# A probability tile's split and turn after the next tile's row maximum, q' of the next batch first, padded keys, another order of the setup

### What does this kernel compute?

```python
x = layernorm(x, gamma_media, beta_media)            # (8, 1601, 512)
latents = layernorm(latents, gamma_lat, beta_lat)    # (8, 64, 512)
kv = jnp.concatenate((x, latents * kv_gate), axis=1)
q = (latents @ Wq).reshape(b, n, HEADS, DIM_HEAD)
k = (kv @ Wk).reshape(b, f + n, HEADS, DIM_HEAD)
v = (kv @ Wv).reshape(b, f + n, HEADS, DIM_HEAD)
sim = jnp.einsum('bqhd,bkhd->bhqk', q * SCALE, k)
sim = sim - jax.lax.stop_gradient(jnp.max(sim, axis=-1, keepdims=True))
sim = jnp.where(valid_full[:, None, None, :], sim, NEG_INF)
attn = jax.nn.softmax(sim, axis=-1)
out = jnp.einsum('bhqk,bkhd->bqhd', attn, v).reshape(b, n, HEADS * DIM_HEAD)
return out @ Wout
```

### Which lines change?

- VectorE's order in a batch: a probability tile's low half and turn come after the next tile's four chunk maxima and row maximum, where they stood between those chunk maxima before. The statistics of the next media start at tile 0, the rest is spread otherwise, and the low half of u comes ahead of the media's halves and turns.
- TensorE: q' of the next batch ahead of the first attend pass, where it followed its first quarter.
- GpSimd: q of a batch in 16 operations (tile by tile) where it was 4; the second part of the media's rstd after the sends of tile 3.
- The keys of a batch are padded to 13 * 128 = 1664 (before 1632), so the last chunk is one product of 384 columns, where it was one of 256 and one of 96.
- Setup: other banks for the transposes, the gated latents from VectorE, all media statistics ahead of the first halves, halves of the weights in one step less, another interleaving of the media tiles.

```diff
-    KP = FULL * P + REM32
+    KP = MT * P
-    PARTS = [range(0, 6), range(6, 13)]
+    HALF = 6
+    PARTS = [range(0, 5), range(5, 13)]
...
             def queries(b):
-                for h in range(2):
-                    for i in range(2):
-                        last = pool.tensor_scalar(qnow[b % 2][h][:, :, NQ * i:NQ * i + NQ], qT[h][:, :, b * NQ:(b + 1) * NQ],
-                                                  head_of[:, i:i + 1], None, ALU.mult)
+                for t in range(NT):
+                    if b == 0:
+                        pool.wait_ge(s_lpl, t + 1)
+                    for h in range(2):
+                        for i in range(2):
+                            last = pool.tensor_scalar(qnow[b % 2][h][:, t, NQ * i:NQ * i + NQ], qT[h][:, t, b * NQ:(b + 1) * NQ],
+                                                      head_of[:, i:i + 1], None, ALU.mult)
                 last.then_inc(s_qn, 1)
...
-            pool.wait_ge(s_lpl, NT)
             queries(0)
...
                 if b < B - 1:
                     media_rstd(b + 1, 0)
-                    media_rstd(b + 1, 1)
                 send_probs(pool, s_pu, b, 3, UPPER)
                 if b < B - 1:
+                    media_rstd(b + 1, 1)
...
             for dt in range(DT):
                 act.wait_ge(s_ltp, dt + 1)
-                act.activation(latT[:, dt, :], [*pu, *pv][dt][:], ACT.Identity, bias=bl_col[:, dt:dt + 1], scale=gl_col[:, dt:dt + 1]).then_inc(s_lth, 1)
-                act.activation(latT2[:, dt, :], [*pu, *pv][dt][:], ACT.Identity, bias=blg_col[:, dt:dt + 1], scale=glg_col[:, dt:dt + 1]).then_inc(s_lth, 1)
+                act.activation(latT[:, dt, :], psim[dt][:], ACT.Identity, bias=bl_col[:, dt:dt + 1], scale=gl_col[:, dt:dt + 1]).then_inc(s_lth, 1)
...
-            media_stats(0, range(0, 6))
+            media_stats(0, PARTS[0])
             media_var(0, 0)
+            for dt in range(DT):
+                dve.wait_ge(s_lth, dt + 1)
+                dve.tensor_scalar(latT2[:, dt, :], latT[:, dt, :], gk[:, 0:1], bm_col[:, dt:dt + 1], ALU.mult, ALU.subtract).then_inc(s_lt2, 1)
+            media_stats(0, PARTS[1])
+            media_var(0, 1)
...
-            prepare(0, range(4, 6))
-            media_stats(0, range(6, MT))
-            media_var(0, 1)
+                if t in (1, 2):
+                    prepare(0, range(3 + t, 4 + t))
+            prepare(0, range(6, 8))
...
-            AHEAD = ((), (), (range(0, 1), range(1, 2)), (range(2, 4), range(4, 6)))
+            AHEAD = (range(0, 2), range(2, 3), range(3, 4), range(4, 5))
             for b in range(B):
                 last = b == B - 1
-                chunk_max(b, 0, 0)
-                if b > 0:
-                    u_lo(b - 1, 1, 1)
-                for c in range(1, NC):
-                    chunk_max(b, 0, c)
-                row_max(b, 0)
-                if b > 0:
-                    heads_lo(b - 1, 1)
-                for t in range(1, NT):
+                for t in range(NT):
                     if b == 0 and t == 2:
                         latent_values()
+                    if t > 1:
+                        row_scale(b, t - 1)
                     chunk_max(b, t, 0)
-                    row_scale(b, t - 1)
-                    chunk_max(b, t, 1)
-                    if not last and t > 1:
-                        media_stats(b + 1, AHEAD[t][0])
-                    probs_lo(b, t - 1)
-                    chunk_max(b, t, 2)
-                    turn_probs(b, t - 1)
-                    chunk_max(b, t, 3)
+                    if t == 0 and b > 0:
+                        u_lo(b - 1, 1, 1)
+                    if t == 1:
+                        row_scale(b, 0)
+                    for c in range(1, NC):
+                        chunk_max(b, t, c)
                     row_max(b, t)
-                    if not last and t > 1:
-                        media_stats(b + 1, AHEAD[t][1])
+                    if t == 0 and b > 0:
+                        heads_lo(b - 1, 1)
+                    if t > 0:
+                        probs_lo(b, t - 1)
+                        turn_probs(b, t - 1)
+                    if not last:
+                        media_stats(b + 1, AHEAD[t])
                     if b == 0 and t == 2:
                         wv_lo()
-                if not last:
-                    media_var(b + 1, 0)
-                    media_stats(b + 1, range(6, 8))
                 row_scale(b, 3)
...
-                    media_stats(b + 1, range(8, MT))
-                    media_var(b + 1, 1)
+                    media_var(b + 1, 0)
+                    media_stats(b + 1, range(5, 9))
                 probs_lo(b, 3)
                 turn_probs(b, 3)
-                if not last:
-                    prepare(b + 1, range(0, 5))
                 u_lo(b, 0, 0)
                 if not last:
-                    prepare(b + 1, range(5, 6))
+                    media_stats(b + 1, range(9, MT))
+                    media_var(b + 1, 1)
+                    prepare(b + 1, range(0, 3))
                 u_lo(b, 0, 1)
                 if not last:
-                    prepare(b + 1, range(6, 9))
+                    prepare(b + 1, range(3, 9))
...
-                attend(b, 0, 0)
                 if b < B - 1:
                     q_keyspace(b + 1)
-                for dt in range(1, DT):
+                for dt in range(DT):
                     attend(b, 0, dt)
                 attend(b, 1, 0)
```

More of the change, by code:

```diff
@@ L159, in turned @@
             return xturn[g % 3][:, 0:n * D].rearrange("p (c s t j) -> p c s t j", c=NB, s=n, t=DT)
-        def rows(k):
-            return P if k < FULL else REM32
         def runs(b):
@@ L166, in runs @@
             while k < FULL:
-                n = min(FULL - k, NSLOT - row_slot(b, k))
+                n = min((HALF if k < HALF else FULL) - k, NSLOT - row_slot(b, k))
                 out_.append((k, n))
@@ L170, in runs, with loads @@
             return out_
+        def loads(b, part):
+            return sum(sum(1 for k, _ in runs(i) if (k >= HALF) == part) + ((1 if i < B - 1 else 2) if part else 0) for i in range(1, b + 1))
         def halves(b, k, n):
@@ L180, in perceiver_kernel @@
         s_id, s_zero = sem("constants_ready"), sem("zeroed")
-        s_lst, s_lrs, s_col, s_lat = sem("latent_stats_step"), sem("latent_rstd_ready"), sem("gated_columns"), sem("latents_ready")
+        s_lst, s_lrs, s_lat = sem("latent_stats_step"), sem("latent_rstd_ready"), sem("latents_ready")
         s_wkp, s_wkn = sem("wk_transposed"), sem("wk_turned")
         s_wkg, s_wkc, s_wkl = sem("wk_scaled_mean"), sem("wk_centred_hi"), sem("wk_lo")
-        s_ltp, s_lth = sem("latents_transposed"), sem("latents_t_and_shifted")
+        s_ltp, s_lth, s_lt2 = sem("latents_transposed"), sem("latents_t"), sem("latents_t_shifted")
         s_lp, s_lph, s_lpl = sem("latent_queries_keys_product"), sem("latent_queries_keys_hi"), sem("latent_queries_keys_lo")
@@ L214, in send_media @@
             for a in groups:
-                m = n if GROUPS[g][-1] < FULL or a < REMB else n - 1
                 for c in range(NB):
-                    queue.dma_start(xT[Q * c:Q * c + Q, a, k:k + m, :, :].rearrange("p k t j -> p k (t j)"),
-                                    turned(g)[Q * a:Q * a + Q, c, 0:m, :, :].rearrange("p s t j -> p s (t j)")).then_inc(ready[g], ONE_DMA)
+                    queue.dma_start(xT[Q * c:Q * c + Q, a, k:k + n, :, :].rearrange("p k t j -> p k (t j)"),
+                                    turned(g)[Q * a:Q * a + Q, c, :, :, :].rearrange("p s t j -> p s (t j)")).then_inc(ready[g], ONE_DMA)
         def send_probs(queue, ready, b, t, groups):
@@ L238, in media0 @@
                 else:
-                    sp.dma_start(slots[0:REM32, row_slot(0, FULL), :], ctx_rows[FULL * P:FULL * P + REM32, :]).then_inc(s_x0[g], 16)
+                    sp.dma_start(slots[:, row_slot(0, FULL), :], ctx_rows[FULL * P:MT * P, :]).then_inc(s_x0[g], 16)
             sp.dma_start(xres[:], x.rearrange("b n d -> (b n) d").rearrange("(t p) d -> p t d", p=P)).then_inc(s_xin, 16)
@@ L337, in load_media @@
                     act.dma_start(slots[:, row_slot(b, k):row_slot(b, k) + n, :],
-                                  ctx_in[b:b + 1, k * P:(k + n) * P, :].rearrange("o (t p) d -> p (o t) d", p=P)).then_inc(s_x[b % 2], 16)
+                                  ctx_in[b:b + 1, k * P:(k + n) * P, :].rearrange("o (t p) d -> p (o t) d", p=P)).then_inc(s_x[0 if k < HALF else 1], 16)
                 r = row_slot(b, FULL)
                 if b < B - 1:
-                    act.dma_start(slots[0:REM32, r, :], ctx_rows[b * F + FULL * P:b * F + FULL * P + REM32, :]).then_inc(s_x[b % 2], 16)
+                    act.dma_start(slots[:, r, :], ctx_rows[b * F + FULL * P:b * F + MT * P, :]).then_inc(s_x[1], 16)
                 else:
-                    act.dma_start(slots[0:REM, r, :], ctx_rows[b * F + FULL * P:(b + 1) * F, :]).then_inc(s_x[b % 2], 16)
```

(152 more changed lines are left out.)

9 lines of the change are left out of this document (removed).

### Where does the old version spend its time?

One profiled execution on the slowest core, in us unless ns is written; L12 is line 12 of the kernel. 1 busy time (PEld: TensorE's weight loads), 2 busy tenths in 40 slices (PEclk: granted clock), 3 DMA queues, 4 the chain that ended last, 5 costly groups with the idle time before them and its releaser, 6 DMA issues. The chain is left out here.

```text
span 1241.7 us, 24055 instructions
## 1 busy us (share of the span) xinstructions
PE 1091.4 (88%) x9332; PEld 765.5 (62%) x9333; DVE 792.8 (64%) x1662; ACT 548.8 (44%) x729; POOL 419.5 (34%) x740
## 2 busy tenths in 40 slices
PE   4469989889899898898898998869998699988998
PEld 3235676676676676766767757544456477766665
DVE  5453794884966947948849654277777574457381
ACT  5132362453444534624534342245366465466371
POOL 3432171672664634726726622000041021011010
PEclk8778989989999899899899998889999899999999
DMA  6252145344353362353442423313477672447331
GB/s 225 68 155 65 38 114 163 90 126 156 84 157 128 92 198 68 109 168 90 128 157 84 144 59 100 126 44 132 168 259 268 229 272 83 189 148 270 127 138 36
DMA packets 75222, 169.37 MB, mean 136 GB/s; under 512 B 20510, under 2 KB 40990, under 8 KB 65886
## 3 DMA queue, kind: packets, MB, share of 16 engines
q1 hardware_dynamic: 43216, 113.71, 25.9%
q0 software_dynamic: 18672, 28.10, 8.5%
q10 hardware_dynamic: 13214, 25.88, 6.3%
HBM read 110.45 MB, written 1.05 MB: 90 GB/s over the span
## 5 line engine op out<-in xcount | busy, mean ns | idle before, releaser
L740 PE MATMUL p_u<-probs_t,media_slots 128*128 128x256 f16 (+1 forms) x832 | 235.4, 283 | 54.9 <-DMA probs_t<-residual 28.0
L742 PE MATMUL p_u<-probs_t,media_slots 128*128 128x256 f16 (+1 forms) x832 | 235.6, 283 | 0.0
L741 PE MATMUL p_u<-probs_t,media_slots 128*128 128x256 f16 (+1 forms) x832 | 235.4, 283 | 0.0
L230 POOL DMA_DIRECT2D probs_t<-residual x256 | 126.0, 500 | 307.6 <-DVE residual L598 270.2
L740 PE MATMUL p_sim<-media_cols,q_keyspace 128*128 128x384 f16 (+3 forms) x640 | 186.0, 302 | 13.9 <-DMA media_cols<-probs 13.7
L1208 DVE SCALAR_TENSOR_TENSOR weights_split<-w_f,weights_split 128x512 f16<-128x512 f32 x288 | 178.5, 686 | 20.8 <-ACT weights_split L1105 20.1
L741 PE MATMUL p_sim<-media_cols,q_keyspace 128*128 128x384 f16 (+3 forms) x640 | 185.9, 302 | 0.0
L742 PE MATMUL p_sim<-media_cols,q_keyspace 128*128 128x384 f16 (+3 forms) x640 | 183.0, 300 | 0.0
L567 DVE CUSTOM_DVE_ANT_0 probs<-p_sim,mask_bias 128x384 f32<-128x384 f32 (+2 forms) x128 | 73.3, 573 | 133.3 <-PE p_sim L742 125.0
L1105 ACT ACTIVATE weights_split<-w_f 128x2048 f16<-128x2048 f32 x72 | 134.8, 1898 | 19.3 <-DMA w_f<-w 10.2
L217 POOL DMA_DIRECT2D media_cols<-probs x256 | 125.2, 497 | 30.1 <-DVE probs L553 27.2
(11 more groups left out here) (263 smaller groups left out, 2281.7 us busy)
## 6 DMA issues: line engine op xcount, KB each, us to landing
w_f<-w SPq DMA_DIRECT2D x72, 1024.0 KB, 5.1
media_slots<-ctx ACTq DMA_DIRECT2D x5, 3072.0 KB, 11.8
probs_t<-residual SPq DMA_DIRECT2D x256, 56.0 KB, 2.4
probs_t<-residual POOLq DMA_DIRECT2D x256, 56.0 KB, 2.1
media_cols<-probs SPq DMA_DIRECT2D x192, 48.0 KB, 2.2
media_cols<-probs POOLq DMA_DIRECT2D x160, 48.0 KB, 1.9
media_slots<-ctx SPq DMA_DIRECT2D x3, 1024.0 KB, 14.5
media_cols<-probs_pairs SPq DMA_DIRECT2D x64, 48.0 KB, 2.0
```

What stands on the lines that cost most here:

```text
L230: queue.dma_start(pT[t // 2][Q * c:Q * c + Q, t % 2, a, :, :], pturn[Q * a:Q * a + Q, c, :, :]).then_inc(ready[t], ONE_DMA)
L740: pe.matmul(out_, lhs[0], rhs[0], start=first, stop=False)
L741: pe.matmul(out_, lhs[0], rhs[1], start=False, stop=False)
L742: return pe.matmul(out_, lhs[1], rhs[0], start=False, stop=last)
```

### How long did it take before?

| what | value |
|---|---|
| time, median of 3 | 1238.17 us (1235.09 to 1238.8) |
| the profiled execution | 1243.39 us, span 1241.7 us |
| TensorE / VectorE / ScalarE / GpSimd busy | 88% / 64% / 44% / 34% |
| TensorE busy in 283 to 361 us (a steady stretch) | 71.12 of 78 us, granted clock 0.96 |
| TensorE busy in 30 to 60 and 60 to 90 us (setup) | 15.86 and 16.07 of 30 us, granted clock 0.80 and 0.78 |
| GpSimd waiting for VectorE's mean and variance, 0 to 125 us | 36.1 us in 2 waits, longest 25.4 us |
| from the first score matmul of tile 2 to that of tile 3, third batch | 300.32 to 308.77 us |
| first chunk maximum of the third and of the fourth batch | 283.25 and 368.99 us |

### Faster or slower?

The kernel now needs 1.1% more time.

The changed kernel takes 1250.26 us (median of 4 runs, 1244.79 to 1256.48), the kernel before 1236.63 us beside it: a ratio of 1.0106, with a 95% interval of 1.0069 to 1.0143. It is slower by about 13.6 us, where 18 us less were forecast.

What follows compares the result with a forecast made beforehand. The prediction took TensorE to set the pace, with only its waits to be won. It summed 12 us (setup) + 10 (loop) - 4 (padding) = 18 us less, 1220 us, range 1198 to 1241 us.

Steps and rivals of the forecast that it cites:

- The setup, 12 us forecast: Setup: early statistics and q built tile by tile save most of q's 15.8 us wait; none of the media columns' 12.3.
- The next batch's q': Loop: 48 narrow matmuls, about 2.7 us, fill the wait for the probabilities before the first attend pass instead of following it.
- VectorE's low half of u: Loop: it no longer stands behind five media tiles, so 2 us of its 3.9 us a batch are saved.
- Tile 1's turn 1 to 3 us later: Loop: this turn follows the next row maximum and so moves 1 to 3 us later, counted against the savings.
- q in sixteen operations on GpSimd: Loop: sixteen operations for four, 6 to 9 us in all, ahead of tile 1's sends, give back most of 2.7 us.
- Padding, 4 us forecast: Scores: 32 of 1696 columns added, about 0.1 us on each of 32 tiles of 8.45 us, 4 us in all.
- the net of the loop: Loop: gains less what is given back leave about 1.5 us saved in each of 7 batches, 10 us.
- The way to end slower that the prediction named: Loop: tile 1's sends 5 us a batch late beyond q', media late; 7 batches lose 3 us; 1251 us; slower 0.16.

### Why was the prediction wrong?

The forecast was 18 us less, by 12 us in the setup, 10 us in the loop and 4 us given back to padding. The kernel became about 13.6 us slower, 1250.26 against 1236.63 us.

The main cause of the outcome: the next media load, 3.3 MB issued by ScalarE, starts when a batch's attend passes end. The change brought that end forward by 6 us (38.27 us after the first attend matmul instead of 44.50), but not the sending of the turned media that the next scores read, and so the two ran into each other. The 48 KB transfers of the turned media took 6.5 to 6.7 us to land instead of 2.0 to 2.1, the first chunk maximum of the next batch waited 7.7 us for the buffer that they were sent from, and TensorE stood 6 to 7 us a batch ahead of the heads product, whose operand VectorE makes behind that maximum. With only the load held back until those transfers had landed, the kernel took 1197.07 us, 53 us less, and that wait fell from 42.8 to 9.7 us in all.

- The setup, 12 us forecast: right in size, but in part by luck. The first batch's first attend matmul started at 134.27 us instead of 147.11, 12.8 us earlier. The waits were cut otherwise than told: that for q, of which most was to go, only from 15.8 to 11.8 us, and that for the media columns, of which nothing was counted, from 12.3 to 8.0 us. The prediction put the latter down to VectorE's preparation. With the kernel before changed only in that the load is held back, the first turned media landed in 1.9 to 2.2 us instead of 6.5 to 7.2, and that wait was 6.7 us. So about half of it was this same collision, already there in the trace that the prediction was made from.
- The next batch's q' (q times Wk), moved ahead of the first attend pass, fills the wait for the probabilities: it did. With q' put back behind the pass's first quarter that wait rose from 24.3 to 43.5 us. But the time did not rise (1247.99 us), since TensorE waited as much less elsewhere, at the next batch's start above all. And the gap came back in the changed kernel: 26.0 us ahead of the first attend passes before the change, 19.2 us and another 7.2 us for q after it.
- VectorE's low half of u (the probabilities times the media) ahead of the media's halves and turns, 2 us a batch forecast of 3.9: the whole wait for it within the attend passes went, 27.0 us. It is part of what let the load start earlier.
- Tile 1's turn 1 to 3 us later: it hardly moved, from 3.2 us after the start of tile 3's scores to 3.6 us.
- q in sixteen operations on GpSimd, 6 to 9 us a batch estimated: in the third batch they ran from 301.96 to 310.65 us, 8.7 us. With q of all batches but the first put back to four operations, the kernel took 1236.01 us, 14 us less. That is 2 us a batch, so my view that they give back most of the 2.7 us of q' was right.
- Padding, 4 us forecast: a tile's scores took 8.62 us instead of 8.45, which makes 5.4 us on 32 tiles. The forecast's own figures, 32 of 1696 columns of 8.45 us, make 0.16 us a tile and 5.1 us in all; the "about 0.1 us" was rounded too low.
- The step that failed is the net of the loop, "about 1.5 us in each of 7 batches". In the batches with a load it measured 5.24 us the other way (85.50 to 90.74 us). The sum added up TensorE's waits and did not ask what its earlier end would trigger. With the load held back the period was 83.10 us, 2.4 us under the kernel before and 1.5 us under that kernel with the load held back too (84.63 us). So without the collision the loop wins no less than was forecast, though single terms missed in both directions.
- The way to end slower that the prediction named, 1251 us, came near in time partly by luck. It had tile 1's sends 5 us a batch late beyond what q' covers, and the next scores waiting for media that are prepared later. The first did not come: in the third batch GpSimd's sends of tile 1 began 9.9 us after tile 3's first score matmul instead of 7.1, which is about what q' covers. The next batch did wait for its media, but because they landed slowly: they were turned 39.8 us after the first attend matmul in the changed kernel and in the one with the load held back, and only the first of these waited long.

The wait also cost clock. Windows of the changed kernel and of the one with the load held back, over the 9.95 us from the start of the heads product in the fourth batch's scores (the third figure from the end is the granted clock):

```profile
366.05:376.00 9.95, 9.95 (x63) 6.17 (x64) 2.03 (x11) 1.70 (x6) 0.00 (x0) 0.71 0.50 174
```

```profile
342.35:352.30 9.95, 9.56 (x73) 5.52 (x74) 2.14 (x10) 2.38 (x6) 0.26 (x1) 1.00 0.54 178
```

After 6.78 us of idling TensorE was granted 0.71 of full speed and did 63 matmuls; after 0.83 us it was granted all of it and did 73. Over five periods its busy time was 397.75 us at a granted clock of 0.94, against 387.83 at 0.99 for as many matmuls, so of the 7.64 us a batch about 2.0 are longer matmuls at the lower clock and 5.7 idle time. The Trainium skill's "TensorE: Matmul & The Clock Gate" (Part 1: The HAM clock gate) knows two levels, 1.2 GHz when idle or cold and 2.4 GHz when busy; the first matmuls after the long wait, at 0.31 us each where they take 0.22 after the short wait of 0.81 us ahead of the seventh batch's heads, and the 0.71 over the stretch, a mean of both levels, agree.

### What carries over to other kernels?

When a change lets the pacing engine finish a stage earlier, list what that end releases, bulk prefetches first, and look at what is still in flight at that time. A prefetch that isn't urgent should be started by the landing of the small transfers that the next step waits for, not by the end of the stage alone. Look also for a place in the trace before the change where the two already overlap, as they did in the setup here: it shows what the overlap will cost. A gap filled on the pacing engine is a gain only if nothing further on sets when the next stage can begin.

### What did the runs show of the hardware?

In this kernel small transfers slowed down by three beside a bulk load from another queue: 48 KB landed in 6.5 us instead of 2.1 while ScalarE's queue moved its 3.3 MB. The Trainium skill's "DMA: Bandwidth & Descriptors" (Queues, rings and completion order) says that each DMA engine goes round its queue rows packet by packet; the traces agree in so far as transfers of SyncE (6.5 us) and of GpSimd (6.7 us) were slowed alike, by a load from a third queue.

GpSimd's time for an operation of q did not go with its columns alone: one of 64 columns took 432 ns and one of 256 columns 912 ns (medians of the low half, after and before the change), so four of 64 columns cost nearly twice one of 256.
